# Softmax shares of the second attention applied before the transposes instead of after the weighing

**Profiler page.** The page is one execution under the profiler, slowest core; times in us unless marked ns, Lnnn a source line. Parts: engine busy times, 40 slices in busy tenths (PEclk is TensorE's granted clock), DMA queues, the critical chain, the costliest instruction groups (busy, mean ns, idle before and its releaser), DMA issues.

```text
span 148.4 us, 3216 instructions; the slowest of 8 cores (147.7 to 148.4 us)
## 1 busy us (share of the span) xinstructions
PE 140.2 (94%) x1202; PEld 120.0 (81%) x1202; DVE 77.8 (52%) x246; ACT 77.2 (52%) x247; POOL 94.4 (64%) x115
## 2 busy tenths in 40 slices
PE   7979999999999999999999899899997999999992
PEld 7945768677898999999988896677755999999882
DVE  0629994567534453444286457856625762344232
ACT  3104796999841231302045446698862695466520
POOL 1354516999995699698011109999994059969960
PEclk9999999999999999999999999999999999999999
DMA  4999999999992798000049993620000000000001
GB/s 100 206 306 281 358 310 310 349 322 337 319 330 84 257 262 336 7 0 0 0 143 257 298 326 148 214 111 0 0 4 0 0 0 0 4 0 0 0 0 35
DMA packets 5454, 22.31 MB, mean 150 GB/s; under 512 B 704, under 2 KB 1856, under 8 KB 3904
## 3 DMA queue, kind: packets, MB, share of 16 engines
q1 hardware_dynamic: 5024, 21.53, 44.9%
q10 hardware_dynamic: 416, 0.59, 2.1%
HBM read 21.99 MB, written 0.13 MB: 149 GB/s over the span
## 4 chain that ended last, share of the span: by engine, by line
PE 72%; DMA 11%; DVE 7%; ACT 6%; issue 2%; SPq 1%; ACTq 0%; DVEq 0%
PE ps L790 11%; DMA SM<-in_sm 8%; PE ps L568 7%; PE ps L816 6%; PE ps L505 5%; PE ps L513 5%; PE ps L577 3%; PE ps L728 3%; PE ps L693 3%; PE ps L735 3%; PE ps L707 2%; PE ps L455 2%; DMA X<-in_x 2%; PE ps L669 2%; PE ps L477 2%; PE ps L464 2%
## 5 line engine op out<-in xcount | busy, mean ns | idle before, releaser
L1549 POOL TENSOR_TENSOR mlp_low<-mlp_place,high 128x704 fp32r<-128x704 f32 x12 | 20.3, 1692 | 1.0
L1562 POOL TENSOR_TENSOR rs<-ve,negh 128x1 f32<-128x1 f32 x11 | 6.5, 593 | 22.1 <-DVE ve L1140 11.8
L1556 POOL TENSOR_TENSOR fuse_low<-fuse_place,down_high 128x1024 fp32r<-128x1024 f32 (+1 forms) x7 | 14.9, 2148 | 6.6 <-ACT down_high L1052 6.6
L1547 POOL TENSOR_SCALAR high<-mlp_place 128x704 fp32r<-128x704 f32 x12 | 9.3, 779 | 5.6 <-PE ps L647 5.6
L1529 DVE SCALAR_TENSOR_TENSOR rope_place<-SG,cw,ps 128x176 f32<-128x176 f32 x16 | 6.3, 397 | 10.8 <-ACT SG L1098 10.8
L1098 ACT ACTIVATE SG<-ps,rs 128x176 f32<-128x176 f32 x18 | 7.4, 412 | 8.5 <-PE ps L790 8.4
L1611 POOL TENSOR_TENSOR bacc<-bacc,btmp 128x256 f32<-128x256 f32 x15 | 10.9, 726 | 1.3
L816 PE MATMUL ps<-down_high,QH 128*128 128x256 f32 (+1 forms) x50 | 11.0, 297 | 0.4 <-ACT QH L1115 0.4
L568 PEld LDWEIGHTS ps<-HT,mlp_place 128*128 128x128 f32 x96 | 11.0, 192 | 0.1
L568 PE MATMUL ps<-HT,mlp_place 128*128 128x128 f32 x96 | 11.0, 275 | 0.0
L1052 ACT CAST down_high<-fuse_place 128x256 fp32r<-128x256 f32 (+1 forms) x23 | 9.9, 429 | 0.0
(11 more groups left out here) (234 smaller groups left out, 391.8 us busy)
## 6 DMA issues: line engine op xcount, KB each, us to landing
mlp_place<-in_w SPq DMA_DIRECT2D x4, 1056.0 KB, 12.5
fuse_place<-in_w SPq DMA_DIRECT2D x3, 1158.0 KB, 15.5
mlp_place<-in_w SPq DMA_DIRECT2D x3, 768.0 KB, 22.7
mlp_place<-in_w SPq DMA_DIRECT2D x4, 512.0 KB, 21.3
fuse_place<-in_w SPq DMA_DIRECT2D x2, 1024.0 KB, 11.8
fuse_place<-in_w SPq DMA_DIRECT2D x2, 579.0 KB, 12.4
fuse_place<-in_w SPq DMA_DIRECT2D x1, 1152.0 KB, 6.4
moe_place<-in_w SPq DMA_DIRECT2D x1, 1056.0 KB, 19.1
```

Of the source, the lines that this page charges most:

```text
L1547: x.tensor_scalar(high, unit_w(u), 1.0, 0.0, ALU.mult, ALU.add).then_inc(*mark("high"))
L1549: x.tensor_tensor(low, unit_w(u), high.bitcast(F32), ALU.subtract).then_inc(*mark("split", u))
L1556: x.tensor_tensor(low, whole, high.bitcast(F32), ALU.subtract).then_inc(*mark("dlow"))
```

**Timings so far.**

- time, median of 3 runs: 150.43 us
- the profiled execution: its time, its span: 150.19 us, 148.4 us
- TensorE busy: 140.2 us (94%)
- VectorE busy: 77.8 us (52%)
- ScalarE busy: 77.2 us (52%)
- GpSimd busy: 94.4 us (64%)
- the chain that ended last, by engine: TensorE 72%, DMA 11%, VectorE 7%, ScalarE 6%
- median granted TensorE clock: 1.0

**Reference program.**

```python
c_kv = lin(h, W_DKV); k = lin(c_kv, W_UK); v = lin(c_kv, W_UV)     # 16 heads x 128, latent width 64
q = lin(lin(h, W_DQ), W_UQ)
scores = einsum('bqhd,bkhd->bhqk', q, k) / sqrt(128)
probs = softmax(scores, axis=-1)
attn = einsum('bhqk,bkhd->bqhd', probs, v)
x = x + lin(attn, W_O)
```

**Change tried.** The exponentials overwrite the scores in PSUM. VectorE multiplies them by the reciprocals of the row sums on the way to SBUF, so that the transposes take finished probabilities. The share products, their copies and the tiles `RB` go. ScalarE copies the weighed latents to SBUF, which VectorE multiplied before. The scores of pair j + 3 follow the transposes of pair j, and the output of pair j - 1 follows its weighing. The six casts of down weights move to three places ahead of the attention, two chunks in each.

```diff
         def l1_score(j):
...
-                e.wait_ge(*at("rb", j - 3))
+                e.wait_ge(*at("l1p", j - 3))
...
         def l1_turn(j):
-            e.wait_ge(*at("l1e", j))
+            e.wait_ge(*at("l1p", j))
...
-        def l1_turn_shares(j):
-
-            e.wait_ge(*at("l1r", j))
-            for i in range(2):
-                p = x.matmul(bank[l1_score_bank[j % 3]][64 * i:64 * i + 64, 0:128], l1m[:, j, 8 + i:9 + i].to_broadcast([128, 64]), ident,
-                             start=True, stop=True)
-            p.then_inc(*mark("rt", j))
...
         for j in range(8):
             l1_turn(j)
+            if j == 0:
+                l1_score(2)
+            if j + 3 < 8:
+                l1_score(j + 3)
             if j >= 1:
                 l1_weigh(j - 1)
-            l1_turn_shares(j)
-            if j + 2 < 8:
-                l1_score(j + 2)
-            if j >= 1:
                 l1_out(j - 1)
         l1_weigh(7)
         l1_out(7)
...
         relu(0)
+        down_highs(range(0, 2))
         route(0)
...
         relu(1)
+        down_highs(range(2, 4))
         route(1)
...
         latent(0)
+        down_highs(range(4, 6))
...
         def l1_exp(j):
 
             e.wait_ge(*at("l1b", j))
-            if j >= 3:
-                e.wait_ge(*at("l1t", j - 3))
             for i in range(2):
-                p = x.activation(PB[j % 3][:, i, :], bank[l1_score_bank[j % 3]][:, i * 256:i * 256 + 256], ACT.Exp, bias=l1m[:, j, 4 + i:5 + i],
-                                 scale=-1.0, accum_out=l1m[:, j, 6 + i:7 + i])
+                b = bank[l1_score_bank[j % 3]][:, i * 256:i * 256 + 256]
+                p = x.activation(b, b, ACT.Exp, bias=l1m[:, j, 4 + i:5 + i], scale=-1.0, accum_out=l1m[:, j, 6 + i:7 + i])
             p.then_inc(*mark("l1e", j))
...
-        def l1_shares(j):
-            e.wait_ge(*at("rt", j))
+        def l1_weighed(j):
+            e.wait_ge(*at("l1w", j))
             if j >= 2:
-                e.wait_ge(*at("ut", j - 2))
-            x.copy(RB[j % 2][:, :], bank[l1_score_bank[j % 3]][:, 0:128]).then_inc(*mark("rb", j))
+                e.wait_ge(*at("l1o", j - 2))
+            x.copy(UT[j % 2][:, :], bank[l1_bank[j % 2]][:, 0:128]).then_inc(*mark("ut", j))
 
         l1_exp(0)
         fused(6)
+        l1_exp(1)
+        fused(7)
         for j in range(8):
-            if j + 1 < 8:
-                l1_exp(j + 1)
-            if j == 0:
-                fused(7)
             l1_turned(j)
-            l1_shares(j)
-            if j < 6:
-                down_highs(range(j, j + 1))
+            if j >= 1:
+                l1_weighed(j - 1)
+            if j + 2 < 8:
+                l1_exp(j + 2)
+        l1_weighed(7)
...
         def l1_share(j):
             e.wait_ge(*at("l1e", j))
-            x.reciprocal(l1m[:, j, 8:10], l1m[:, j, 6:8]).then_inc(*mark("l1r", j))
-
-        def l1_weighed(j):
-            e.wait_ge(*at("l1w", j))
-            e.wait_ge(*at("rb", j))
-            if j >= 2:
-                e.wait_ge(*at("l1o", j - 2))
-            x.tensor_tensor(UT[j % 2][:, :], bank[l1_bank[j % 2]][:, 0:128], RB[j % 2][:, :], ALU.mult).then_inc(*mark("ut", j))
+            x.reciprocal(l1m[:, j, 8:10], l1m[:, j, 6:8]).then_inc(*mark("dv"))
+            e.wait_ge(*now("dv"))
+            if j >= 3:
+                e.wait_ge(*at("l1t", j - 3))
+            x.tensor_tensor(PB[j % 3], bank[l1_score_bank[j % 3]].rearrange("p (i n) -> p i n", i=2),
+                            l1m[:, j, 8:10].unsqueeze(2).to_broadcast([128, 2, 256]), ALU.mult).then_inc(*mark("l1p", j))
 
         l1_least(0)
         l1_least(1)
         queries_low(1, 0)
         l1_share(0)
         queries_low(1, 1)
...
-        for j in range(8):
-            if j >= 1:
-                l1_weighed(j - 1)
-            if j + 1 < 8:
-                l1_share(j + 1)
-            if j + 2 < 8:
-                l1_least(j + 2)
-        l1_weighed(7)
+        l1_least(2)
+        for j in range(7):
+            l1_share(j + 1)
+            if j + 3 < 8:
+                l1_least(j + 3)
```

More of the change, by code:

```diff
@@ L234, in program @@
     UT = [late(6152 + 128 * i, 128) for i in range(2)]
-    RB = [sb(f"RB{i}", [128, 128]) for i in range(2)]
     pr = sb("pr", [128, EXPERTS + 8])
@@ L1011, in scalar, with down_highs @@
         turn_copy(2, 0)
+        def down_highs(cs):
+            e.wait_ge(*at(f"w_moed{cs[0] // 8}"))
+            e.wait_ge(*at(f"w_moed{cs[-1] // 8 if cs[-1] < 24 else 2}"))
+            e.wait_ge(*(at("ffny", 1, 1) if cs[0] < 6 else at("latq", 1) if cs[0] < 14 else at("l1o", 7)))
+            x.copy(down_parts(cs)[0], down_parts(cs)[2]).then_inc(*mark("dhighs"))
+            for c in cs:
+                S.value["dhigh", c] = now("dhighs")
         relu(0)
+        down_highs(range(0, 2))
         route(0)
```

**Estimate beforehand.** TensorE was taken to bound the second attention. From 150.4 us, minus 1.1 (share products), plus 3.2 (output waits) and 2.2 (start) gave 154.7; the forecast said 154.4 us, range 152.2 to 156.2.

**Outcome.** The edit cost 4.9% of the run time.

| | before | after |
|---|---|---|
| time, median | 150.44 us | 158.34 us (157.07 to 158.94) |
| ratio | | 1.0489, 95% interval 1.0445 to 1.0532 |
| spans of the cores | 147.7 to 148.4 us | 150.7 to 155.7 us |
| granted TensorE clock of the cores | 0.996 to 1.0 | 0.956 to 1.0 |

In some runs, of the unchanged kernel too (up to 167.9 us), two cores of one die (cores 0 to 3 or 4 to 7) show a mean granted clock of 0.81 to 0.83 and the time is some 17 us longer; ratios and comparisons leave these runs out.

A forecast was written before the change was run, and what follows sets the result against it.

The forecast's parts named there:

- the right side: Whole kernel: slower than before, chance 0.70; same 0.27, faster 0.03.
- The step that failed: Start of second attention: VectorE's scaling of pairs 0 and 1 delays TensorE, about 2.2 us lost.
- That the start gets longer: Start of second attention: transposes of pair 1 start near 97.9 us instead of 95.0; scaling takes 0.7 us.
- The wait of the output for the copy: Second attention: output product right behind its weighing costs about 1.07 us, before 0.43; five more pairs pay 0.64, 3.2 us.
- the prediction's sum: Whole kernel: 150.4 - 1.1 + 3.2 + 2.2 = 154.7 us; the forecast said 154.4.
- The gain from the share products: Second attention: dropping them saves 0.22 us a pair; five of eight stand in the chain, 1.1 us.
- That VectorE doesn't bound the pairs: Steady part of second attention: VectorE needs about 2.1 us a pair, under TensorE's new 2.8.
- the stage behind keeps its length: Stage after the second attention: bound by TensorE, so its length doesn't change.
- The rival that was named: Second attention: TensorE's queue hides the weight load, wait 0.3 us, start overlaps better: about 151.9 us; same 0.27, faster 0.03.

**Why the prediction was too low.**

It forecast the right side and missed the size: 154.4 us, at most 156.2, where 158.34 were measured.

- **The step that failed is the one on the start of the attention stage.** The prediction saw that VectorE's scaling of pair 0 and of pair 1 would leave TensorE without work there, and entered it as 2.2 us of lost time and nothing more; it took every later TensorE row at the full clock. TensorE idled 1.88 us ahead of the transposes of pair 0 and 1.2 to 1.6 ahead of those of pair 1; before, it had waited 0.67 and 0.22 us in that place. Behind the first of these stretches the granted clock fell to half on three cores of the profiled run, for up to some 14 us, and a pair that ran in it took 4.35 us in place of 2.56; in each of the five runs three to six cores show such a fall in their mean clock. This is the main cause of the measured loss: with TensorE given useless products in its idle stretches, and nothing else changed, the clock stayed at 0.997 or more on all cores and the kernel took 153.48 us, 4.9 us of the 7.9 less. The rest is there at the full clock too: on a core whose clock stayed the stage takes 3.2 us more, 2.8 at its start and 0.4 behind it.
- **That the start gets longer** was right, and so was its size: the transposes of pair 1 came 2.8 us later after the first scores (2.9 forecast), and the scaling took 0.69 us a pair (0.7 forecast).
- **The wait of the output for the copy** was right in kind and too large. That the output product stands right behind its weighing was put at 0.64 us a pair, from the end of the old stage, where no scores follow. With the output moved behind the next scores and the clock kept, a pair fell from 2.56 to 2.12 us, so the wait is worth 0.44. The difference lies in the scores: behind the transposes they take 0.48 us in the chain, where behind share products they took 0.67. Four pairs have scores in them; too dear by 0.2 each, they make 0.8 us. In the last turns, where the prediction gave the dropped share products nothing, the stage got 0.25 us shorter (5.87 us from the transposes of pair 6 to the end, 6.12 before). Together that is most of the 1.2 us between the prediction's sum, which is one at the full clock (154.7 us), and the 153.48 measured there.
- **The gain from the share products**, 0.22 us a pair, is real: with the wait taken away and the clock kept, a pair takes 2.12 us against 2.35 before.
- **That VectorE doesn't bound the pairs, and that the stage behind keeps its length,** held: with the wait gone the chain of a middle pair holds nothing but TensorE, and the time from the end of the attention to the end of the span is 35.3 us on a core whose clock stayed (115.38 to 150.7), against 35.3 before (113.06 to 148.4).
- **The rival that was named**, as the strongest way to be not slower, assumed that a wait costs only 0.3 us and that the start overlaps better, for 151.9 us. The start did not overlap better. The way that mattered lay on the other side, a slower TensorE, and wasn't among the rivals.

The Trainium skill, in "TensorE: Matmul & The Clock Gate", Part 1 (the HAM clock gate), says of the clock that "the default state is throttled, and activity releases the throttle", with two levels, 1.2 and 2.4 GHz. The traces agree on the levels, as the granted clock is 1.00 or 0.50 over whole stretches, and on the order: in the second attention it was low only after TensorE had idled at the start of the stage. That it starts low these rows do not show. The same section says that the watch over TensorE's activity is free-running and "doesn't reset when your kernel starts". What the five runs of the changed kernel show would fit that: cores that idle alike (2.6 and 2.45 us busy of six) fell or didn't, and other cores fell in each run. That this is the reason is not shown.

**What to carry to other kernels.**

Idle time of TensorE can cost more than its own length: when a change opens a hole in a dense stretch, ask what the clock does behind it, and price the following stretch at half the clock as a case of its own. On eight cores with the slowest as the metric, a fall that meets half of the cores by chance is paid in every run. A copy between two products on the path belongs behind another product that doesn't need it, and a few products without use are a cheap test of whether the clock is the cause.

**What the runs showed of the hardware.**

- One idle stretch of 1.9 us came ahead of the fall. In the changed kernel 20 of 40 core executions fell; on the three of them that were traced the clock was low before the second stretch, of 1.2 to 1.5 us, began. With pair 1 scaled earlier, so that the second stretch no longer followed, 17 of 32 still fell. Waits of 0.67 and 0.22 us in the same place before the change left the clock at 1.00.
- A fall can outlast its cause. Core 2 of the changed kernel stayed at half clock from about 95 to 109 us, with TensorE busy 1.64 to 2.0 of every 2 us from 97 on. Other cores had the full clock back after 3.4 us (granted clock 0.81, 0.50 and 0.84 in the three stretches from 93 to 99 us on core 0). Idle time behind the fall goes with its length: with the second stretch gone no core showed under 0.985 over the span, with it seven of 40 showed 0.956 or 0.957. Why cores of one run differ stays open.
- A product that starts behind a wait costs more than the wait: 0.74 us from the copy's end to the product's end, against 0.43 in the chain when it follows other work.
